# Router weights of experts 2 to 7 in the mixture of eight: from a selecting matmul to broadcast reads from memory

### Which function is being tuned?

```python
# xt: 1024 tokens x 128; E = 8 experts, K = 2, hidden width 128
scores = softmax(xt @ gate_w.T)
top_vals, idx = top_k(scores, K)
weights = take_along_axis(scores, idx, axis=1)
xs = xt[:, None, :] * weights[:, :, None]
for e in range(E):
    mask = (idx == e)
    h  = silu(xs @ w1[e].T + b1[e])
    x2 = h @ w2[e].T + b2[e]
    x3 = xs @ w3[e].T + b3[e]
    y += sum(x2 * x3 * mask[:, :, None], axis=1)
z = (silu(xt @ sw1.T) * (xt @ sw2.T)) @ sw3.T      # shared expert
x = x + tanh(g) * (y + z)
```

### What does the change do?

Experts 0 and 1 keep the bf16 pass. TensorE now also turns the routing weights in f32 (eight transposes, eight rows out, into banks 4 and 5), ScalarE copies the rows out of the banks, they are stored to memory, and for experts 2 to 7 a broadcast read brings one row to all 128 partitions of an SBUF buffer of 512 KB, three buffers in turn. VectorE multiplies the tokens by that buffer instead of by bank 4. The other waits and counts that the diff touches shift with the added signals.

```diff
+        comb_rows2 = nc.dram_tensor("comb_rows_of_8", (8, T), f32).ap()
+        row_halves = [diag[0:8, c, :] for c in range(2)]
+        token_w = [latent_flat[:, 0:T], latent_flat[:, T:2 * T], wd[:, :, :].rearrange("p c t -> p (c t)")]
+        NEAR2 = 4
...
+            def token_weights(e):
+                slot = (e - 2) % 3
+                sp.dma_start(token_w[slot], comb_rows2[e:e + 1, :].to_broadcast([P, T])).then_inc(pair_in[slot], 16)
+
+            sp.wait_ge(m_fullE, 4)
+            for c in range(2):
+                sp.dma_start(comb_rows2[:, c * HALF:c * HALF + HALF], row_halves[c]).then_inc(m_rows, 16)
+            sp.wait_ge(m_rows, 48)
+            for e in range(2, 5):
+                token_weights(e)
             for e in range(4, 8):
                 sp.wait_ge(e_x2, 2 * (e - 4) + 2)
                 sp.dma_start(ring[:, e - 4, 0:384], a["experts2"][e]).then_inc(w_in[e - 4], 16)
+                if e < 7:
+                    sp.wait_ge(e_xs, 2 * (e - 2) + 2)
+                    token_weights(e + 1)
...
             def weight(k):
...
-                if k < 2:
-                    pe.wait_ge(m_combE, 3 + k)
+                if k == 0:
+                    pe.wait_ge(m_fullE, 3)
...
+            def turn_rows():
+                pe.wait_ge(m_combE, 4)
+                for c in range(2):
+                    for j in range(BH):
+                        last = nc.tensor.transpose(bank[4 + c][0:8, j * P:j * P + P],
+                                                   routing(0, 2 * BH, 8)[:, BH * c + j, :], ident[:, :])
+                    last.then_inc(m_full, 1)
...
+                    if k == 1:
+                        turn_rows()
...
             for k in range(16):
                 e, c = k // 2, k % 2
-                if k + 2 < 16:
+                if k + 2 < NEAR2:
                     weight(k + 2)
...
+                    for c in range(2):
+                        act.wait_ge(m_full, 2 + c + 1)
+                        fn(row_halves[c], bank[4 + c][0:8, :], ACT.Copy).then_inc(m_fullE, 1)
...
             def weighed(k):
-                c = k % 2
-                dve.wait_ge(e_wb, k + 1)
+                e, c = k // 2, k % 2
+                slot = (e - 2) % 3
+                if k < NEAR2:
+                    dve.wait_ge(e_wb, k + 1)
+                    shares = bank[4][:, :]
+                else:
+                    dve.wait_ge(pair_in[slot], 32 + 16 * ((e - 2) // 3 + 1))
+                    shares = token_w[slot][:, c * HALF:c * HALF + HALF]
                 if k >= 2:
                     dve.wait_ge(e_xl, k - 1)
-                v.tensor_tensor(wa[:, c, :], xn[:, c, :], bank[4][:, :], ALU.mult).then_inc(e_xs, 1)
+                v.tensor_tensor(wa[:, c, :], xn[:, c, :], shares, ALU.mult).then_inc(e_xs, 1)
```

More of the change, by code:

```diff
@@ L293, in pair_fills @@
         def pair_fills(m, q):
-            return 32 * (m["n"] + (q - 5) // 4 + 1)
+            again = m["n"] * (2 if slot_of(q) < 3 else 1)
+            return 32 * (again + (q - 5) // 4 + 1)
         def unit_banks(v):
@@ L473, in moe_rest @@
                     refill(q)
-                sp.wait_ge(m_fullE, 2 * n + 2)
+                sp.wait_ge(m_fullE, 4 * n + 2)
                 sp.dma_start(comb_rows[n], comb_f[0:m["E"], :]).then_inc(m_rows, 16)
-                sp.wait_ge(m_rows, 16 * (n + 1))
+                sp.wait_ge(m_rows, 48 * n + 16)
                 for q in range(5, pairs + 1):
@@ L1074, in moe @@
                 for v in range(2):
-                    pe.wait_ge(m_fullE, 2 * n + v + 1)
+                    pe.wait_ge(m_fullE, 4 * n + v + 1)
                     down(v)
@@ L1656, in full_out @@
                     rows = slice(0, m["E"])
-                    act.wait_ge(m_full, 2 * n + c + 1)
+                    act.wait_ge(m_full, 4 * n + c + 1)
                     fn(comb_f[rows, c * HALF:c * HALF + HALF], bank[6 + c][rows, :], ACT.Copy).then_inc(m_fullE, 1)
```

### What did one profiled run look like?

The page is one execution under the profiler, slowest core; times in us unless marked ns, Lnnn a source line. Parts: engine busy times, 40 slices in busy tenths (PEclk is TensorE's granted clock), DMA queues, the critical chain, the costliest instruction groups (busy, mean ns, idle before and its releaser), DMA issues.

```text
span 569.6 us, 10070 instructions
## 1 busy us (share of the span) xinstructions
PE 525.8 (92%) x3523; PEld 382.0 (67%) x3527; DVE 365.6 (64%) x690; ACT 358.4 (63%) x703; POOL 271.7 (48%) x255
## 2 busy tenths in 40 slices
PE   9996778999999988999889998998889999999997
PEld 6465556786556766777545555576677888888885
DVE  4786638565634558777574667589277666666665
ACT  3674747665765457888655665656675566666663
POOL 7059975671040100101023688400144888888884
PEclk8897999999999999999999999999999999999999
DMA  8300001431000000000000100100011766665751
GB/s 266 148 2 2 2 2 46 121 76 42 0 1 1 1 1 1 2 1 2 1 1 1 30 26 20 50 2 2 2 35 35 200 176 181 170 186 169 186 127 38
DMA packets 14849, 33.53 MB, mean 59 GB/s; under 512 B 2912, under 2 KB 8432, under 8 KB 14672
## 3 DMA queue, kind: packets, MB, share of 16 engines
q1 hardware_dynamic: 14800, 32.89, 20.2%
HBM read 32.03 MB, written 0.85 MB: 58 GB/s over the span
## 4 chain that ended last, share of the span: by engine, by line
PE 66%; DVE 11%; ACT 9%; issue 7%; POOL 5%; DMA 1%; SPq 0%; ACTq 0%; DVEq 0%; POOLq 0%
PE bank L993 9%; PE bank L994 9%; PE bank L995 9%; PE bank L748 3%; ACT wa L1584 3%; PE bank L711 2%; DVE top_wide L1937 2%; PE bank L1386 2%; PE bank L705 2%; PE bank L1261 2%; PE bank L1275 2%; PE bank L1250 2%; PE bank L857 1%; PE bank L694 1%; PE bank L1218 1%
## 5 line engine op out<-in xcount | busy, mean ns | idle before, releaser
L549 POOL TENSOR_TENSOR h_lo<-wc,h_hi 128x512 fp32r<-128x512 f32 x54 | 70.2, 1302 | 13.5 <-ACT h_hi L1653 12.8
L993 PE MATMUL bank<-xn_hi,w_hi 128*128 128x512 f32 x168 | 65.9, 392 | 3.4 <-DVE xn_lo L2181 3.1
L995 PE MATMUL bank<-xn_hi,w_lo 128*128 128x512 f32 x168 | 65.5, 390 | 0.0
L994 PE MATMUL bank<-xn_lo,w_hi 128*128 128x512 f32 x168 | 65.5, 390 | 0.0
L2170 DVE TENSOR_TENSOR wb<-arena,bank 128x512 f32<-128x512 f32 x64 | 44.0, 688 | 33.2 <-PE bank L995 33.2
L1653 ACT ACTIVATE h_hi<-wc 128x512 fp32r<-128x512 f32 x54 | 34.0, 632 | 37.7 <-DVE wc L2178 28.0
L541 POOL TENSOR_TENSOR w_lo<-ring,w_hi 128x384 fp32r<-128x384 f32 x42 | 42.6, 1016 | 16.3 <-ACT w_hi L1630 16.3
L649 POOL TENSOR_TENSOR x<-x,upd 128x128 f32 x8 | 6.0, 752 | 83.5 <-ACT upd L1501 83.5
L549 POOL TENSOR_TENSOR h_lo<-arena,h_hi 128x512 fp32r<-128x512 f32 x26 | 33.7, 1295 | 21.2 <-ACT h_hi L1653 21.1
L1937 DVE TENSOR_REDUCE top_wide<-bank 128x8 f32<-128x1024 f32 x32 | 37.7, 1219 | 5.5 <-PE bank L805 5.5
L993 PEld LDWEIGHTS bank<-xn_hi,w_hi 128*128 128x128 f32 x168 | 31.5, 188 | 11.0 <-POOL w_lo L541 3.4
(11 more groups left out here) (369 smaller groups left out, 1372.7 us busy)
## 6 DMA issues: line engine op xcount, KB each, us to landing
arena<-comb_rows SPq DMA_DIRECT2D x64, 256.0 KB, 4.1
ring<-in_experts SPq DMA_DIRECT2D x42, 192.0 KB, 2.5
ring<-in_experts SPq DMA_DIRECT2D x8, 256.0 KB, 3.8
mats<-in_mats SPq DMA_DIRECT2D x1, 1472.0 KB, 9.8
mats<-in_mats SPq DMA_DIRECT2D x1, 832.0 KB, 6.2
mats<-in_mats SPq DMA_DIRECT2D x2, 320.0 KB, 7.8
x<-in_x_t SPq DMA_DIRECT2D x1, 512.0 KB, 4.2
context<-in_ctx_t SPq DMA_DIRECT2D x1, 512.0 KB, 5.0
```

The source lines that it names most:

```text
L549: nc.gpsimd.tensor_tensor(h_lo[:, v % 3, :], hidden_of(v), h_hi[:, v % 3, :].bitcast(f32), ALU.subtract).then_inc(m_h_lo, 1)
L993: mm(out, w, x_, start=start, stop=False)
L994: mm(out, w, x_rest, start=False, stop=False)
L995: return mm(out, w_rest, x_, start=False, stop=stop)
```

### How fast was the old version?

| what | value |
|---|---|
| time, median of three runs | 570.8 us |
| span of the profiled execution | 569.6 us |
| TensorE busy over the span | 92% |
| late product to late product in the chain, 322.46 to 325.22 us | 2.76 us, others 2.69 us |
| TensorE, VectorE, ScalarE, GpSimd busy in 312 to 330 us (18 us) | 18.00, 12.16, 10.57, 12.73 us |
| the same in 330 to 352 us (22 us) | 20.41, 14.73, 13.89, 17.56 us |
| granted TensorE clock in both stretches | 1.00 |
| GpSimd low part of an expert's weights, `w_lo<-ring,w_hi`, x4 | 0.73 us each |
| turning 128x16 routing weights in the first mixture, L1038, x8 | 1.0 us for all |
| loads of pair weights in the mixtures of pairs, 256 KB | 4.1 us from issue to landing |

### Did it help?

The kernel now needs 0.72% more time.

The changed kernel takes 575.1 us (median; 573.3 to 578.1, 20 runs) where the kernel before takes 570.5 us (569.1 to 577.9, 20 runs). The ratio of the means is 1.0072, 95% interval 1.0052 to 1.0092, or 4.1 us more. Forecast were 576 us and slower. All ratios leave out launches more than 1.5% above the fastest of their kernel.

The account below looks back on a forecast made before the run. The prediction took the shared SBUF queue of GpSimd and VectorE to bound the mixture of eight, 39.1 us against TensorE's 32.4 us. 6.7 - 2 - 0.5 + 1.0 = +5.2 us gave 576 us, range 571.5 to 580.

Parts of the forecast that it names:

- The direction and its cause: Mixture of eight: weighings now in SBUF alone take turns with GpSimd; 576 us, slower by over 0.5% at chance 0.72.
- The front: Ahead of the units, eight small transposes add 1.0 us, by those of the first mixture.
- The queue: GpSimd and VectorE work in SBUF alone: 6.0 us for two units, 0.73 us more for four pairs; six pairs 39.1 us.
- TensorE's pace and the value of its passes: In the mixture of eight TensorE sets the pace, 2.7 us a unit; twelve passes of 0.24 us removed save 2.9 us.
- the other outcome, 568 us: Weighings slip into GpSimd's gaps, TensorE's saving stands, two pauses of about 0.6 us vanish: 568 us; faster by over 0.5%: 0.10.
- The run-ahead: Units done up to two ahead hide perhaps 2 us of the 6.7 us; last units at TensorE's pace save 0.5 us.
- The reads: Broadcast reads of router weights for the weighings land in time: about 4 us each, asked for some 8 us ahead.

### Why was the prediction right, and which sizes were off?

Three words are used here. The units are the sixteen expert halves of the mixture, from the first expert product to the next stage, and the front is what lies between the turning of the routing weights and that product; a weighing is VectorE's product of tokens and router weights for one unit. Their lengths are those of profiled executions at a granted clock of 1.00.

**The direction and its cause were right.** The forecast was 576 us, the result 575.1 us, 4.1 us more than before by the means (ratio 1.0072, 1.0052 to 1.0092). The main cause: after the change VectorE multiplies the tokens by router weights that lie in SBUF, and an operation of VectorE whose inputs all lie in SBUF takes turns with GpSimd's operations. In the changed kernel with just this operand taken from a bank, the weighing went from about 1.17 us on average back to 0.68 us, the units from 49.4 to 45.8 us and the kernel to 571.0 us. With the operand in SBUF, but GpSimd's seven sums cut to 16 columns, the units took 46.2 us. With the bf16 passes kept and the operand in SBUF, they took 49.6 us.

The Trainium skill says in "SBUF — State Buffer", section "Who interferes with whom", that a VectorE instruction with two SBUF inputs contends with a GpSimd instruction that reads SBUF, while one with at most one SBUF input, outside the two-port modes, does not. The traces agree: the weighing lasted 1.64 to 1.80 us with both inputs in SBUF behind a GpSimd subtraction, and 0.68 us with one in a bank.

**The front: right.** Eight small transposes were put at 1.0 us, by those of the first mixture; the front grew from 8.72 to 9.70 us.

**The queue: right in size.** The prediction added up the undisturbed work of GpSimd and VectorE that has all inputs in SBUF: 6.0 us for two units, and 6.7 us where an expert's weights are split as well. Measured were 6.55 us in the second half of the changed kernel. Whether this work is itself the limit, or a loop of waits that its turns lengthen, was tested by moving ScalarE's rounding of the tokens behind its silu: TensorE then waited at another place, and two units still took 6.3 us, the sixteen 49.0 us. So the work accounts for most of it; in the changed kernel about 0.6 us of each 6.55 us are left free in the queue.

**TensorE's pace and the value of its passes: wrong.** The prediction had TensorE set the pace, with 2.7 us for every unit, and 12 passes of 0.24 us, 2.9 us in all, to be gained if nothing else moved. In the kernel before, four units took 11.8 us in the second half, 2.94 us each: there GpSimd already held VectorE's addition to x up by 1.0 us, and TensorE waited for the weighing behind it, as the chain of waits of the kernel before shows (L1361 is the spreading pass):

```profile
331.64 0.76 DVE wc L2366
332.43 1.74 DVE x L2381
334.19 0.70 DVE wa L2373
334.93 0.39 PE bank L1361
...
343.41 0.76 DVE wc L2366
344.19 1.74 DVE x L2381
```

The last twelve units took 33.2 us (319.60 to 352.84), where the prediction had 32.4. But these pauses are not the whole reason that the passes were worth little. With the operand in a bank, the kernel without the twelve passes did the last twelve units in 33.6 us and the kernel with them in 33.7 us, and the first five of these units took 13.85 us without the passes and 13.67 us in the kernel before, where TensorE had been busy without a break. It waited for others instead, at 324.4 us for 0.43 us for ScalarE's silu. Only in the first three units after the first did a missing pass return its 0.22 us, 0.65 us in all. So the removal shortened the units by 0.8 us (46.56 to 45.80) with the operand in a bank, by 0.2 us (49.63 to 49.43) with it in SBUF, and never by 2.6 or more. The sentence of the prediction on the other outcome, 568 us, rested on this saving; even with the queue relieved the kernel took 571.0 us.

**The run-ahead: a guess that came out near.** From 39.1 us for the last twelve units the prediction took off 2 us for units done ahead and 0.5 us at the end, 36.6 us; measured were 36.8. No row gave these two amounts, so that they fit is luck. The sum came out 0.9 us too high (+5.2 us, where front and units together give +4.3) by what it had of TensorE: the twelve units took 0.8 us more before than the 32.4 it set against them, and 0.65 us were saved in the first four units; 0.4 us more passed between the last unit and the next stage.

**The reads: right.** They were said to land in time. VectorE's idle time before the weighings was 0.1 us, and with all additions in place but all passes and the bank operand kept the kernel took 1.8 us more than before by the ratio (1.0032, 0.9997 to 1.0067), of which 1.0 us was the front.

What stays open is what sets the pace once the operand is in a bank, 11.7 us for four units in the second half. Taking ScalarE's rounding out of that loop didn't shorten them (46.05 us for the units against 45.80). GpSimd's hold on the addition to x is in every such stretch, but a run without it wasn't made.

### What carries over to other kernels?

Before an operand moves from a bank to SBUF, ask which engine reads SBUF beside it: the operation's own duration, undisturbed, stayed 0.68 us, but twelve of them joined a queue with GpSimd that then had almost no room, and cost 3.6 us. Add up the work of both engines in such operations for one round of the loop, and compare it with TensorE's round; here 6.55 us against 5.5. And don't price work by an engine's busy share: TensorE was busy for 18.00 of 18 us in the first half of the units and waited in the second, and in both, but for the first units, passes taken from it returned next to nothing: it waited for the other engines instead.

### What I had not expected of the hardware

Broadcast reads of one 4 KB row to 128 partitions, 512 KB each, landed 3.7 us after issue in the median (3.3 to 5.9 us), and six of them beside the units hardly touched them (46.56 us with all passes and the bank operand kept, 46.11 before).

Launches of one and the same kernel spread by more than the effect of most edits, and the granted clock shows part of it: from 9 to 18 us it was 0.62 in the profiled execution of before and 1.00 in that of the changed kernel, which did the same work there 2.3 us faster (between the same two operations of ScalarE, 9.25 to 18.18 us before and 9.64 to 16.26 us after). Launches with a mean granted clock of 0.991 took 569.1 to 570.3 us before (nine of the launches beside the experiments) and 573.3 to 573.6 us after the change (four), which is the same loss of about 4 us. But at 0.979 the changed kernel still took from 574.1 to 577.9 us, so the mean clock alone doesn't order the launches. The comparison of stretches at a clock of 1.00 separated kernels whose launches overlapped.
